# Nine constant product calls instead of twenty ahead of batch 0's transposes, with new orders on all engines

## The chip, the cores and the metric

The kernel runs on one core of one Trainium2 chip. The metric is device time in microseconds (us) of one execution; the lower the better. The core has five engines, each with its own list of instructions that it works off in order: TensorE (PE in the rows; PEld is its loading of weights), VectorE (DVE), ScalarE (ACT), GpSimd (POOL), and SyncE (SP), which here only issues transfers. They wait for one another through semaphores.

## The reference: one decoder layer

Four batches of 256 rows by 256 columns, float32, go through three blocks, each added to its input:

```
x = x + attn(layernorm(x))       # q, k, v = 256x256 products; rotary on q, k; 16 heads of 16;
                                 # linear attention in chunks of 128 with a decay per head;
                                 # rms norm; product with Wo
x = x + xattn(layernorm(x), ctx) # kv = ctx Wk' + b; sim = (p kv) kv'; norm; softmax -> 256x256
x = x + ffn(layernorm(x))        # router: top 2 of 8 experts; expert e: 256x256 product We[e] + be[e]
```

## The kernel before, in words

Each batch is two tiles of 128 rows. The float32 products of the weights are done in three parts: each operand is split into a high part of fewer bits and a low rest, and high*high, low*high and high*low are summed (`split_product`, L1539). So every weight and every activation gets a copy to its high part (ScalarE, names ending in `_high`) and a subtraction for its low part (VectorE or GpSimd, names ending in `_low`).

The work is cut into small named functions, called with the batch, the tile and the bank of PSUM (eight banks of 128x512 float32; 0 to 3 are `low` in the rows, 4 to 7 `high`). For each engine the calls stand in one long list, written out, with the waits between them; an engine can't go past a wait. There are no loops over batches; the four batches are interleaved in these lists. The loads are issued by SP in one fixed list: x of batch 0, the three parts of the weights of q, k and v, x of batches 1 and 2 with the constants, decay and ctx among them, x of batch 3, small weights, Wo, the experts' weights w_e in two halves of 1 MB, gamma and beta, the router's w_r, and last the experts' bias b_e, in three loads of 8 rows each:

```
def load_b_e():
    for k in range(3):
        sp.dma_start(b_e[32 * k:32 * k + E], be).then_inc(s_be, 16)
```

ScalarE copies it with `b_e_high` (L549), which waits for all three.

What TensorE does first: constant products of a zero tile, whose results nothing reads (L1544, `keep_clock(k, n)`: k calls into bank n); then the transposes of batch 0, `x_T(0)` (L1549), for which ScalarE and VectorE make the centred halves of x (`x0_shift` L581, `x0_centre` L914); more constant products; and the first product of q and k for batch 0's second tile in three pieces, as its operands become ready: `first_high` (L1680), `first_weight_low` (L1684), `first_low` (L1688). Then follow, per batch, `qk_product` and `v_product` (both L1539), `qk_T` (L1586), `scores` (L1593), `state_product` (L1601), `attend` (L1610, L1614), `project` (L1628), the cross attention (`kv_T`, `x1_T`, `pkv_product`, `similarity`) and, from about 70 us on, `router` (L1656), `gate_T` (L1662) and the `unit` products (L1539): two experts for one tile at a time; VectorE multiplies each expert's 128x256 with its gate and adds it to the output in `unit_add` (L1065), for the four `unit_one` products, which have one expert each, in `unit_one_add` (L1070).

Copies out of PSUM that the change moves on ScalarE: `x_high` (L574), `qk_out` (L589), `v_out` (L594), `q_out` (L602), `k_out` (L598), `w_e_high` (L553), `w_qkv_high` (L540), `x1_mean` (L624). On VectorE: `rotate_add` (L930), `small_low` (the low parts of b_e, L890, and of w_r, L891), `scores_decay` (L942), `state_mask` (L946). On GpSimd: `rotate_sin` (L443), `k_decay` (L449), `w_e_low` (L429).

Of the kernel before, what the change touches and what calls it, by code (L numbers as in the profile page):

```python
# [83 lines left out]
def decoder_layer(nc, x, ctx, wq, wk, wv, wo, rms_w, w_k, b_k, ln_gamma, ln_beta, wr, we, be,  # L84
                  consts, decay, out):
    with ExitStack() as stack:
# [238 lines left out]
        def _(sp):  # L325
# [85 lines left out]
        def _(pool):  # L411
# [40 lines left out]
            def rms_pow(b):  # L452
                power(rms_rs[b % 2], rms_ve[b % 2], s_rms_pow)
# [16 lines left out]
            rotate_sin(0)  # L470
            pool.wait_ge(s_wo, 48)
# [63 lines left out]
        def _(act):  # L535
# [200 lines left out]
            k_out(2, 4)
            act.wait_ge(s_attend, 3)
            v_out(3, 0, 6)
            act.wait_ge(s_q_decay, 3)
            q_out(2, 1, 4)  # L740
# [1207 lines left out]
```

## Time and profile before

| | |
|---|---|
| median of 3 runs | 131.57 us (131.4 to 132.08) |
| the profiled execution | 131.31 us, its span 129.5 us |
| TensorE busy | 123.8 us, 96% of the span |
| VectorE busy | 107.5 us, 83% |
| ScalarE, GpSimd busy | 64.3 us, 37.7 us |

The span runs from the first to the last instruction in the trace; the execution's own time is 1.8 us longer. Busy shares don't count waiting. Matmuls overlap: the length of one is more than the distance to the next, so a row's length is that of its first to its last instruction, ends included.

### The profile page before, as it was taken

To read this page: it belongs to the slowest core of one execution; us is meant where nothing else is said; L and a number is where in the kernel's file an instruction comes from. 1 tells how busy PE (TensorE), PEld (TensorE's weight loads), DVE (VectorE), ACT (ScalarE), POOL (GpSimd) and SP (SyncE) were. 2 spreads that over 40 slices of the span, in tenths; PEclk is the share of its full clock that TensorE was granted. 3 is DMA by queue.
4 is the path that set the end of the run, shared out by engine and by line. 5 is a ranking of instruction groups with operands and counts; after the bars stand their busy time and mean duration, and the time that the engine had idled before them with its cause. 6 is when DMAs were issued, how large, how long until landed. Compare 5 with 4: busy or idle time off the path is not lost.

```text
span 129.5 us, 2804 instructions
## 1 busy us (share of the span) xinstructions
PE 123.8 (96%) x1073; PEld 100.3 (77%) x1073; DVE 107.5 (83%) x320; ACT 64.3 (50%) x185; POOL 37.7 (29%) x50
## 2 busy tenths in 40 slices
PE   6999999987999999999999999999999999999991
PEld 6997889765788768777877787858888788887780
DVE  0588699299978669969997979998699999899893
ACT  3644999986232798735979563635261101100000
POOL 8012259999941200052072324030402000000000
PEclk9999999999999999999999999999999999999999
DMA  3999995000000000000000000011000010100103
GB/s 101 338 414 261 256 362 163 1 3 0 8 0 5 0 0 5 0 5 0 0 5 0 0 0 0 0 47 44 0 0 0 0 41 0 46 0 3 41 0 122
DMA packets 8109, 7.34 MB, mean 57 GB/s; under 512 B 2312, under 2 KB 7968, under 8 KB 7968
## 3 DMA queue, kind: packets, MB, share of 16 engines
q1 hardware_dynamic: 7952, 7.11, 17.5%
q8 instruction: 8, 0.13, 0.4%
q10 hardware_dynamic: 144, 0.07, 0.3%
q14 instruction: 5, 0.04, 0.1%
HBM read 6.12 MB, written 1.05 MB: 55 GB/s over the span
## 4 chain that ended last, share of the span: by engine, by line
PE 67%; DVE 10%; SPq 9%; DMA 8%; ACT 2%; issue 2%; DVEq 0%
PE high L1539 20%; PE low L1539 16%; DMA w_e<-in_L_ffn_We 8%; PE high L1610 6%; PE low L1593 5%; PE high L1628 5%; DVE probs L942 4%; SPq L327 3%; PE high L1549 3%; DVE xin L1065 3%; PE low L1645 1%; DVE xin L1070 1%; PE high L1656 1%; PE high L1638 1%; PE low L1656 1%
## 5 line engine op out<-in xcount | busy, mean ns | idle before, releaser
L942 DVE TENSOR_TENSOR probs<-low,dec 128x1024 f32<-128x1024 f32 x16 | 19.0, 1217 | 2.9 <-PE low L1593 2.9
L1065 DVE SCALAR_TENSOR_TENSOR xin<-low,gate_x,xin 128x256 f32<-128x256 f32 x32 | 15.1, 479 | 0.5
L1065 DVE SCALAR_TENSOR_TENSOR xin<-high,gate_x,xin 128x256 f32<-128x256 f32 x28 | 13.3, 480 | 0.8 <-PE high L1539 0.4
L1539 PE MATMUL high<-w_e_hi,h3T_hi 128*128 128x512 f32 (+1 forms) x36 | 11.1, 390 | 0.0
L429 POOL TENSOR_TENSOR w_e_lo<-w_e,w_e_hi 128x512 fp32r<-128x512 f32 x8 | 11.1, 1419 | 0.0
L1539 PE MATMUL low<-w_e_hi,h3T_hi 128*128 128x512 f32 x32 | 10.7, 415 | 0.0
L1539 PE MATMUL high<-w_e_lo,h3T_hi 128*128 128x512 f32 (+1 forms) x36 | 10.4, 371 | 0.0
L1539 PE MATMUL high<-w_e_hi,h3T_lo 128*128 128x512 f32 (+1 forms) x36 | 10.4, 370 | 0.0
L1610 PE MATMUL high<-probs,vpad 128*32 128x128 f32 x256 | 9.4, 276 | 1.0 <-DVE state L946 0.9
L1539 PE MATMUL low<-w_e_lo,h3T_hi 128*128 128x512 f32 x32 | 10.1, 396 | 0.0
L1539 PE MATMUL low<-w_e_hi,h3T_lo 128*128 128x512 f32 x32 | 10.1, 396 | 0.0
L462 POOL TENSOR_TENSOR x<-x,mean 128x512 f32<-128x512 f32 x4 | 4.3, 1068 | 18.2 <-DVE eps_sim L968 18.2
L1593 PE MATMUL low<-qx,kT 32*128 32x256 f32 x128 | 9.2, 400 | 0.1
L1544 PE MATMUL high<-busy 128*128 128x128 f32 x52 | 8.1, 326 | 1.1 <-DVE busy L880 1.1
L1610 PEld LDWEIGHTS high<-probs,vpad 128*32 128x32 f32 x256 | 6.6, 109 | 2.9 <-DVE state L946 1.3
L1539 PE MATMUL high<-w_qkv_hi,xT_hi 128*128 128x256 f32 (+1 forms) x30 | 8.3, 359 | 0.3 <-POOL w_qkv_lo L433 0.3
L1544 PEld LDWEIGHTS high<-busy 128*128 128x128 f32 x52 | 7.8, 241 | 1.1 <-DVE busy L880 1.1
L443 POOL TENSOR_TENSOR rot_b<-qk,cst 128x256 f32<-128x256 f32 x8 | 6.6, 841 | 6.3 <-ACT qk L589 6.3
L1539 PE MATMUL high<-w_qkv_lo,xT_hi 128*128 128x256 f32 (+1 forms) x30 | 7.6, 335 | 0.0
L1539 PE MATMUL high<-w_qkv_hi,xT_lo 128*128 128x256 f32 (+1 forms) x30 | 7.6, 334 | 0.0
L1539 PEld LDWEIGHTS high<-w_e_hi,h3T_lo 128*128 128x128 f32 x36 | 6.5, 188 | 1.3
L1539 PEld LDWEIGHTS high<-w_e_lo,h3T_hi 128*128 128x128 f32 x36 | 6.5, 188 | 1.3
(194 smaller groups left out, 295.4 us busy)
## 6 DMA issues: line engine op xcount, KB each, us to landing
w_e<-in_L_ffn_We SPq DMA_DIRECT2D x2, 1024.0 KB, 7.7
xin<-in_x SPq DMA_DIRECT2D x4, 256.0 KB, 5.0
dec<-in_decay SPq DMA_DIRECT2D x1, 1024.0 KB, 7.3
out<-xin SPq DMA_DIRECT2D x8, 128.0 KB, 1.7
w_qkv<-in_L_attn_Wq SPq DMA_DIRECT2D x1, 256.0 KB, 3.4
w_qkv<-in_L_attn_Wk SPq DMA_DIRECT2D x1, 256.0 KB, 4.4
w_qkv<-in_L_attn_Wv SPq DMA_DIRECT2D x1, 256.0 KB, 4.7
cin<-in_ctx SPq DMA_DIRECT2D x1, 256.0 KB, 7.9
```

The costliest lines, as they stand in the source:

```text
L327: sp.dma_start(xin[b][:], x[b].rearrange("(t p) d -> p t d", p=P)).then_inc(s_x[b], 16)
L429: gp.tensor_tensor(w_e_lo[:, c, cols], w_e[:, c, cols], w_e_hi[:, c, cols].bitcast(F32), ALU.subtract).then_inc(s_w_e_low, 1)
L443: o = gp.tensor_tensor(rot_b[b % 2][:, :, :, a, :], v[:, :, :, 1 - a, 0:ROT], sin[:, :, a, :].unsqueeze(2).to_broadcast([P, TILES, 2 * H, ...
L462: gp.tensor_tensor(x1[b][:], x1[b][:], mean3[b][:].unsqueeze(2).to_broadcast([P, TILES, D]), ALU.subtract).then_inc(s_x1_centre, 1)
L942: ve.tensor_tensor(probs[:, t, i, :], low[:, 2 * i:2 * i + 2, :].rearrange("p a n -> p (a n)"), dec[:, i, :], ALU.mult).then_inc(s_scores_ ...
L1065: ve.scalar_tensor_tensor(out=xin[b][:, t, :], in0=bank(n)[:, (e % 2) * D:(e % 2 + 1) * D], scalar=gate_x[b % 2][:, t, e:e + 1], in1=xin[b ...
L1539: mm = pe.matmul(dst, a[:, c, a_cols], w[:, c, b_cols], start=(n == 0 and c == 0), stop=(n == 2 and c == KC - 1))
L1544: pe.matmul(bank(n)[:, 0:P], busy[:], busy[:], start=True, stop=True)
L1549: mm = pe.transpose(bank(n)[:, c * T + t * P:c * T + (t + 1) * P], src[:, t, c * P:(c + 1) * P], ident)
L1593: mm = pe.matmul(low[:, r, g * 2 * P:(g + 1) * 2 * P], kT[b % 2][rows, t, g, :], qx[b % 2][rows, t, g, :, :], start=True, stop=True)
L1610: mm = pe.matmul(at[32 * q:32 * q + 32, t, g, :], vpad[b % 2][:, t, g * 8 + q * 2 + par, :], pr[:, t, q // 2, q % 2, g, par, :], start=(pa ...
L1628: mm = pe.matmul(bank(n)[:, t * D:(t + 1) * D], a[b % 2][:, t, g, :], w[:, g, :], start=(k == 0 and g == 0), stop=(k == 2 and g == GROUPS ...
```

## The change

`keep_clock(20, 7)` ahead of `x_T(0)` becomes `keep_clock(9, 7)`, and `keep_clock(6, 6)` behind it `keep_clock(2, 6)`. No other instruction is added or taken away. All engines' lists are put in a new order, with other PSUM banks and the waits that go with it; only the list of loads stays. Batch 1 is the first in the cross attention and the experts, where it was batch 0. The core of the diff (SP, GpSimd, ScalarE, VectorE, TensorE; twelve columns of indentation left out):

```diff
-sp.wait_ge(s_unit_add, 14)
+sp.wait_ge(s_unit_add, 24)
+store(0, 1)
+sp.wait_ge(s_unit_add, 29)
+store(1, 0)
+sp.wait_ge(s_unit_add, 31)
 store(0, 0)
-sp.wait_ge(s_unit_add, 16)
-store(0, 1)
-sp.wait_ge(s_unit_add, 27)
+sp.wait_ge(s_unit_add, 32)
 store(1, 1)
-sp.wait_ge(s_unit_add, 32)
-store(1, 0)
-sp.wait_ge(s_unit_add, 52)
...
 pool.wait_ge(s_qk_out, 2)
 pool.wait_ge(s_cst, 16)
 rotate_sin(0)
+pool.wait_ge(s_rotate_add, 1)
+k_decay(0)
 pool.wait_ge(s_wo, 48)
 w_o_scale()
 pool.wait_ge(s_qk_out, 4)
 rotate_sin(1)
-pool.wait_ge(s_rotate_add, 1)
-k_decay(0)
 pool.wait_ge(s_w_e_high, 1)
-w_e_low(0, 3)
+w_e_low(0, 1)
+pool.wait_ge(s_w_e_high, 2)
 w_e_low(0, 2)
-pool.wait_ge(s_w_e_high, 2)
-w_e_low(1, 0)
-w_e_low(1, 1)
+pool.wait_ge(s_w_e_high, 3)
+w_e_low(1, 3)
 pool.wait_ge(s_rotate_add, 2)
 k_decay(1)
-pool.wait_ge(s_w_e_high, 3)
+w_e_low(1, 2)
 w_e_low(0, 0)
-w_e_low(0, 1)
-pool.wait_ge(s_qk_out, 7)
+w_e_low(0, 3)
+pool.wait_ge(s_qk_out, 6)
 rotate_sin(2)
-pool.wait_ge(s_w_e_high, 4)
-w_e_low(1, 3)
-w_e_low(1, 2)
+w_e_low(1, 1)
+w_e_low(1, 0)
+pool.wait_ge(s_rotate_add, 3)
+k_decay(2)
...
 act.wait_ge(s_wqkv[2], 16)
 w_qkv_high(2)
+act.wait_ge(s_qk_product, 1)
+qk_out(0, 1, 5)
 act.wait_ge(s_x_stats, 2)
 x_centre(1)
-act.wait_ge(s_v_product, 1)
-v_out(0, 0, 7)
-act.wait_ge(s_qk_product, 1)
-qk_out(0, 1, 6)
-act.wait_ge(s_x_T, 2)
-x_high(1, 5)
+act.wait_ge(s_qk_product, 2)
+qk_out(0, 0, 7)
 act.wait_ge(s_x_stats, 3)
 x_centre(2)
-act.wait_ge(s_qk_product, 2)
-qk_out(0, 0, 4)
+act.wait_ge(s_v_product, 1)
+v_out(0, 0, 5)
+v_out(0, 1, 5)
+act.wait_ge(s_x_T, 2)
+x_high(1, 7)
+act.wait_ge(s_x_T, 3)
+x_high(2, 6)
 act.wait_ge(s_ctx_T, 1)
-ctx_out(6)
-act.wait_ge(s_x_T, 3)
-x_high(2, 5)
-v_out(0, 1, 7)
+ctx_out(4)
+act.wait_ge(s_qk_T, 2)
+k_out(0, 0)
+q_out(0, 0, 0)
 act.wait_ge(s_x_stats, 4)
 x_centre(3)
 act.wait_ge(s_qk_product, 3)
 qk_out(1, 1, 4)
-act.wait_ge(s_w_o_scale, 1)
-w_o_high()
+act.wait_ge(s_q_decay, 1)
+q_out(0, 1, 0)
 act.wait_ge(s_qk_product, 4)
 qk_out(1, 0, 7)
+act.wait_ge(s_be, 48)
+b_e_high()
 act.wait_ge(s_we[0], 16)
+w_e_high(0, 0)
+act.wait_ge(s_qk_product, 5)
+act.wait_ge(s_k_decay, 1)
+qk_out(2, 0, 4)
 w_e_high(0, 1)
+act.wait_ge(s_we[1], 16)
+w_e_high(1, 1)
 act.wait_ge(s_v_product, 2)
 v_out(1, 1, 4)
-act.wait_ge(s_x_T, 4)
-x_high(3, 7)
 v_out(1, 0, 4)
-act.wait_ge(s_qk_T, 2)
-k_out(0, 0)
-q_out(0, 0, 0)
-act.wait_ge(s_we[1], 16)
-w_e_high(1, 0)
-act.wait_ge(s_q_decay, 1)
-q_out(0, 1, 0)
-act.wait_ge(s_qk_product, 5)
-act.wait_ge(s_k_decay, 1)
-qk_out(2, 0, 5)
 act.wait_ge(s_gb, 32)
 negate()
+w_e_high(1, 0)
+act.wait_ge(s_qk_product, 6)
+qk_out(2, 1, 6)
 act.wait_ge(s_wr, 16)
 w_r_high()
-act.wait_ge(s_be, 48)
-b_e_high()
-w_e_high(0, 0)
-act.wait_ge(s_qk_T, 4)
+act.wait_ge(s_q_decay, 2)
 k_out(1, 4)
-act.wait_ge(s_k_decay, 2)
-qk_out(3, 1, 7)
+q_out(1, 1, 4)
 q_out(1, 0, 4)
+w_o_high()
+act.wait_ge(s_v_product, 3)
+v_out(2, 0, 7)
...
+act.wait_ge(s_v_product, 4)
+v_out(3, 0, 7)
+v_out(3, 1, 7)
+act.wait_ge(s_residual1, 4)
+x1_mean(1)
 act.wait_ge(s_kv_T, 1)
-kv_out(0, 5)
-q_out(3, 1, 6)
-q_out(3, 0, 6)
-act.wait_ge(s_residual1, 2)
-x1_mean(0)
+kv_out(0, 3)
+act.wait_ge(s_qk_product, 8)
+qk_out(3, 1, 2)
...
+small_low()
+dve.wait_ge(s_x_high, 4)
+x_low(3, 4)
...
+dve.wait_ge(s_scores, 7)
+scores_decay(3, 1, 1)
+scores_decay(3, 1, 0)
...
-keep_clock(20, 7)
+keep_clock(9, 7)
 pe.wait_ge(s_x0_shift, 1)
 pe.wait_ge(s_x0_centre, 1)
 pe.wait_ge(s_ident, 16)
 x_T(0, 7)
-keep_clock(6, 6)
+keep_clock(2, 6)
 pe.wait_ge(s_x_high, 1)
-first_high(6)
+first_high(5)
 pe.wait_ge(s_w_qk_low, 2)
-first_weight_low(6)
+first_weight_low(5)
+pe.wait_ge(s_x_low, 1)
+first_low(5)
+qk_product(0, 0, 7)
+pe.wait_ge(s_qk_out, 1)
 pe.wait_ge(s_w_v_low, 1)
-pe.wait_ge(s_x_low, 1)
-v_product(0, 7)
-first_low(6)
-pe.wait_ge(s_x_centre, 1)
-x_T(1, 5)
-qk_product(0, 0, 4)
+v_product(0, 5)
+pe.wait_ge(s_qk_out, 2)
+x_T(1, 7)
+pe.wait_ge(s_x_centre, 2)
+x_T(2, 6)
 pe.wait_ge(s_ctx, 16)
-pe.wait_ge(s_qk_out, 1)
-ctx_T(6)
-pe.wait_ge(s_x_centre, 2)
-pe.wait_ge(s_x_low, 2)
-x_T(2, 5)
-pe.wait_ge(s_qk_out, 2)
-qk_product(1, 1, 4)
-pe.wait_ge(s_v_out, 2)
-qk_product(1, 0, 7)
-pe.wait_ge(s_qk_out, 3)
-v_product(1, 4)
-pe.wait_ge(s_qk_out, 4)
-x_T(3, 7)
+ctx_T(4)
 pe.wait_ge(s_rotate_add, 1)
 qk_T(0, 0, 0)
 qk_T(0, 1, 0)
-qk_product(2, 0, 5)
-pe.wait_ge(s_x_low, 4)
-qk_product(3, 1, 7)
-pe.wait_ge(s_v_out, 4)
-pe.wait_ge(s_k_decay, 1)
-state_product(0, 4)
+pe.wait_ge(s_ctx_out, 1)
+pe.wait_ge(s_x_low, 2)
+qk_product(1, 1, 4)
+qk_product(1, 0, 7)
+pe.wait_ge(s_qk_out, 3)
+pe.wait_ge(s_x_low, 3)
+qk_product(2, 0, 4)
 pe.wait_ge(s_q_out, 2)
 scores(0, 0)
-pe.wait_ge(s_state_mask, 1)
+pe.wait_ge(s_qk_out, 4)
+pe.wait_ge(s_k_decay, 1)
+state_product(0, 7)
 pe.wait_ge(s_qk_out, 5)
+v_product(1, 4)
+qk_product(2, 1, 6)
+pe.wait_ge(s_v_out, 4)
+pe.wait_ge(s_rotate_add, 2)
 qk_T(1, 0, 4)
 qk_T(1, 1, 4)
-qk_product(2, 1, 6)
-pe.wait_ge(s_qk_out, 6)
-state_product(1, 7)
 pe.wait_ge(s_scores_decay, 2)
 scores(0, 1)
-pe.wait_ge(s_state_mask, 2)
-attend(0, 0, 7)
+pe.wait_ge(s_qk_out, 6)
+attend(0, 0, 6)
+v_product(2, 7)
+pe.wait_ge(s_q_out, 4)
+pe.wait_ge(s_k_decay, 2)
+state_product(1, 5)
+x_T(3, 4)
+pe.wait_ge(s_scores_decay, 4)
+attend(0, 1, 6)
+scores(1, 1)
+pe.wait_ge(s_v_out, 6)
+pe.wait_ge(s_x_low, 4)
+qk_product(3, 0, 7)
+pe.wait_ge(s_rotate_add, 3)
+qk_T(2, 1, 4)
+qk_T(2, 0, 4)
 pe.wait_ge(s_qk_out, 7)
-qk_product(3, 0, 6)
-pe.wait_ge(s_q_out, 4)
+pe.wait_ge(s_k_decay, 3)
+state_product(2, 7)
...
+qk_product(3, 1, 2)
+pe.wait_ge(s_v_out, 8)
+pe.wait_ge(s_kv_centre, 3)
+kv_T(1, 7)
+pe.wait_ge(s_residual1, 4)
+x1_T(1, 6)
+pe.wait_ge(s_qk_out, 8)
+scores(2, 0)
...
+pe.wait_ge(s_gates, 1)
+gate_T(1, 2)
...
+unit(2, 3, 1, 7)
+pe.wait_ge(s_unit_add, 58)
+unit_one(3, 7, 1, 1)
```

Lines without a sign stand in both lists; between the parts shown the order is new as well. `x_stats`, `x_centre` and the q, k, v products of batch 0 come in nearly the same order as before; `v_product(3)` and `qk_product(3,1)` come far later (behind `project(1)`), `project(0)` and `project(1)` earlier.

## Rows read from the trace of the kernel before

**Rows 1.** The page, part 1: busy us of each engine, share of the span, instructions.

```profile
PE 123.8 (96%) x1073; PEld 100.3 (77%) x1073; DVE 107.5 (83%) x320; ACT 64.3 (50%) x185; POOL 37.7 (29%) x50
```

**Rows 2.** TensorE's timeline, 1 to 10: start, length (us), line, names, count.

```profile
1.05 6.56 PE L1544 MATMUL high<-busy 128*128 128x128 f32 x40 [1.05 <-DVE busy L880]
1.64 1.06 PE L1544 MATMUL high<-busy 128*128 128x128 f32 x4
4.99 0.61 PE L1544 MATMUL high<-busy 128*128 128x128 f32 x4
7.45 0.60 PE L1549 MATMUL high<-cst,xc 128*128 128x128 f32 x4
9.14 0.72 PE L1680 MATMUL high<-w_qkv_hi,xT_hi 128*128 128x512 f32 x2
```

**Rows 3.** TensorE's timeline, 24 to 32; in brackets idle time ahead and its end.

```profile
24.44 1.15 PE L1593 MATMUL low<-qx,kT 32*128 32x256 f32 x16
...
28.44 0.71 PE L1601 MATMUL high<-vpad,kd 128*128 128x128 f32 x4 [0.44 <-ACT qk L589]
...
31.16 1.08 PE L1610 MATMUL high<-probs,vpad 128*32 128x128 f32 x32 [0.94 <-DVE state L946]
```

**Rows 4.** The timeline of all engines, 126.3 to 127.5.

```profile
126.34 0.40 PE L1539 MATMUL high<-w_e_lo,h3T_hi 128*128 128x256 f32 x2
126.34 1.06 DVE L1070 SCALAR_TENSOR_TENSOR xin<-high,gate_x,xin 128x256 f32<-128x256 f32 x2
```

**Rows 5.** ScalarE's timeline, 4.2 to 8.6.

```profile
4.50 0.51 ACT L581 ACTIVATE xc<-xin,x_nmean 128x256 f32<-128x256 f32 x1
...
6.18 0.62 ACT L540 CAST w_qkv_hi<-w_qkv 128x512 fp32r<-128x512 f32 x1 [0.66 <-DMA w_qkv<-in_L_attn_Wk]
8.08 0.59 ACT L574 CAST xT_hi<-high 128x512 fp32r<-128x512 f32 x1 [1.28 <-PE high L1549]
```

**Rows 6.** ScalarE's timeline, 22 to 26.

```profile
22.60 1.05 ACT L553 CAST w_e_hi<-w_e 128x1024 fp32r<-128x1024 f32 x1 [0.18 <-DMA w_e<-in_L_ffn_We]
...
25.46 0.42 ACT L549 CAST b_e_parts<-b_e 128x256 fp32r<-128x256 f32 x1
```

**Rows 7.** TensorE's timeline, 16 to 21: the first rows of four calls.

```profile
16.77 0.63 PE L1539 MATMUL high<-w_qkv_hi,xT_hi 128*128 128x512 f32 x2
...
18.17 0.39 PE L1539 MATMUL high<-w_qkv_hi,xT_hi 128*128 128x256 f32 x2
...
19.58 0.60 PE L1549 MATMUL high<-cst,xc 128*128 128x128 f32 x4
...
20.81 0.48 PE L1539 MATMUL high<-w_qkv_hi,xT_hi 128*128 128x512 f32 x1
```

**Rows 8.** SP's timeline: issues of loads.

```profile
15.87 0.53 SPq L364 DMA_DIRECT2D w_r<-in_L_ffn_Wr  x1
16.44 1.07 SPq L368 DMA_DIRECT2D b_e<-in_L_ffn_be  x3
```

**Rows 9.** Windows: busy us (instructions) of engines, clock, DMA share, GB/s.

```profile
20.50:20.75 0.25, 0.25 (x5) 0.25 (x3) 0.22 (x1) 0.25 (x2) 0.25 (x1) 1.00 1.18 280
...
22.75:23.00 0.25, 0.25 (x3) 0.19 (x1) 0.13 (x1) 0.25 (x1) 0.25 (x1) 1.00 0.04 2
```

**Rows 10.** Issues of loads: count, KB each, us from issue to landing.

```profile
w_r<-in_L_ffn_Wr SPq DMA_DIRECT2D x1, 8.0 KB, 7.6
```

**Rows 11.** The tile w_e, its two loads.

```profile
DMA to landing us min/median/max: 5.7/7.7/9.7
```

**Rows 12.** VectorE's timeline, 28 to 30.3.

```profile
28.04 1.24 DVE L890 TENSOR_TENSOR b_e_parts<-b_e,b_e_parts 32x256 fp32r<-32x256 f32 x1
29.29 1.15 DVE L891 TENSOR_TENSOR w_r_hi_lo<-w_r,w_r_hi_lo 128x16 fp32r<-128x16 f32 x1
```

**Rows 13.** The page, part 5: count, busy us, mean ns, idle before.

```profile
L942 DVE TENSOR_TENSOR probs<-low,dec 128x1024 f32<-128x1024 f32 x16 | 19.0, 1217 | 2.9 <-PE low L1593 2.9
```

**Rows 14.** Windows of 1 us behind the end; the clock is third from last.

```profile
131.00:132.00 1.00, 0.00 (x0) 0.00 (x0) 0.00 (x0) 0.00 (x0) 0.00 (x0) 0.83 0.00 0
```

More of the change, by code:

```diff
@@ L736, in _ @@
[L736 to L740, printed above, removed]
+            w_o_high()
+            act.wait_ge(s_v_product, 3)
+            v_out(2, 0, 7)
+            act.wait_ge(s_x_T, 4)
+            x_high(3, 4)
+            act.wait_ge(s_attend, 2)
+            v_out(2, 1, 7)
+            act.wait_ge(s_qk_product, 7)
+            qk_out(3, 0, 7)
+            act.wait_ge(s_qk_T, 6)
+            q_out(2, 1, 4)
@@ new lines, in _ @@
+            dve.wait_ge(s_x2_pow, 1)
+            gate_arg(1)
+            index_float(1)
+            dve.wait_ge(s_top_step, 5)
+            one_hot(1)
+            dve.wait_ge(s_gate_exp, 1)
+            gate_total(1)
+            dve.wait_ge(s_gate_step, 1)
+            gate_first(1)
+            dve.wait_ge(s_gate_step, 2)
+            gate_second(1)
+            dve.wait_ge(s_gate_second, 1)
+            gate_part(1)
+            dve.wait_ge(s_gate_step, 3)
+            gate_sum(1)
+            dve.wait_ge(s_softmax_exp, 3)
@@ L1532, in _ @@
[L1532 removed]
+            unit_one_add(3, 7, 1, 1)
         @block.tensor
@@ L1756, in _ @@
-            state_product(2, 5)
-            v_product(3, 6)
-            pe.wait_ge(s_scores_decay, 6)
-            scores(1, 1)
-            pe.wait_ge(s_state_mask, 3)
-            pe.wait_ge(s_v_out, 6)
-            qk_T(2, 1, 4)
-            pe.wait_ge(s_square_add, 1)
-            square_sum(0, 7)
-            qk_T(2, 0, 4)
-            pe.wait_ge(s_rms_var, 1)
-            attend(1, 0, 7)
-            pe.wait_ge(s_scores_decay, 8)
-            attend(1, 1, 7)
-            pe.wait_ge(s_v_out, 7)
@@ new lines, in _ @@
+            qk_T(2, 1, 4)
+            qk_T(2, 0, 4)
+            pe.wait_ge(s_qk_out, 7)
+            pe.wait_ge(s_k_decay, 3)
+            state_product(2, 7)
+            pe.wait_ge(s_scores_decay, 6)
+            scores(1, 0)
+            pe.wait_ge(s_state_mask, 3)
+            attend(1, 1, 7)
+            pe.wait_ge(s_att_low, 1)
+            project(0, 6)
+            pe.wait_ge(s_q_out, 6)
+            square_sum(0, 5)
+            pe.wait_ge(s_wx, 32)
+            w_ctx_T(4)
+            pe.wait_ge(s_scores_decay, 8)
@@ new lines, in _ @@
+            attend(1, 0, 7)
+            scores(2, 1)
+            pe.wait_ge(s_w_ctx_out, 1)
+            pe.wait_ge(s_rms_var, 1)
+            kv_product(4)
+            pe.wait_ge(s_att_low, 2)
+            square_sum(1, 7)
+            project(1, 6)
+            pe.wait_ge(s_rms_var, 2)
+            v_product(3, 7)
+            pe.wait_ge(s_kv_centre, 1)
+            kv_T(0, 3)
+            qk_product(3, 1, 2)
+            pe.wait_ge(s_v_out, 8)
+            pe.wait_ge(s_kv_centre, 3)
+            kv_T(1, 7)
@@ new lines, in _ @@
+            attend(2, 0, 4)
+            pe.wait_ge(s_rotate_add, 4)
+            qk_T(3, 0, 0)
+            qk_T(3, 1, 0)
+            pe.wait_ge(s_k_decay, 4)
+            state_product(3, 5)
+            pe.wait_ge(s_sim_scale, 2)
+            x1_T(0, 7)
+            pe.wait_ge(s_square_add, 3)
+            square_sum(2, 6)
+            pe.wait_ge(s_att_low, 3)
+            project(2, 4)
+            pe.wait_ge(s_rms_var, 3)
+            pe.wait_ge(s_x1T_out, 2)
+            pkv_product(0, 6)
@@ L1857, in _ @@
[L1857 to L1871 removed]
+            pe.wait_ge(s_h3_low, 1)
@@ new lines, in _ @@
+            router(1, 5)
+            pe.wait_ge(s_pkv_out, 3)
+            unit(1, 0, 0, 4)
+            pe.wait_ge(s_logits, 1)
+            unit(1, 1, 0, 5)
+            pe.wait_ge(s_scores_decay, 16)
+            attend(3, 0, 3)
+            attend(3, 1, 3)
+            pe.wait_ge(s_gates, 1)
+            gate_T(1, 2)
+            unit(1, 0, 1, 1)
+            pe.wait_ge(s_gateT_out, 1)
+            bias_product(1, 2)
+            pe.wait_ge(s_att_low, 4)
+            project(3, 7)
+            pe.wait_ge(s_bias_add, 2)
@@ new lines, in _ @@
+            x2_T(0, 2)
+            pe.wait_ge(s_square_add, 4)
+            square_sum(3, 3)
+            unit(1, 2, 0, 6)
+            pe.wait_ge(s_unit_add, 4)
+            similarity(2, 4, 5)
+            unit(1, 2, 1, 3)
+            pe.wait_ge(s_unit_add, 7)
+            x1_T(3, 6)
+            pe.wait_ge(s_unit_add, 8)
+            unit(1, 1, 1, 1)
+            pe.wait_ge(s_sim_scale, 6)
+            router(0, 5)
+            pe.wait_ge(s_x1T_out, 4)
+            pkv_product(3, 6)
+            unit(0, 1, 1, 4)
@@ L1872, in _ @@
+            pe.wait_ge(s_pkv_out, 4)
+            similarity(3, 6, 7)
+            pe.wait_ge(s_residual2, 6)
+            x2_T(2, 5)
+            unit(0, 0, 0, 2)
+            pe.wait_ge(s_gates, 2)
+            gate_T(0, 0)
+            pe.wait_ge(s_unit_add, 10)
+            unit(0, 1, 0, 1)
+            pe.wait_ge(s_gateT_out, 2)
+            bias_product(0, 0)
+            pe.wait_ge(s_unit_add, 12)
+            unit(0, 2, 1, 3)
             pe.wait_ge(s_sim_scale, 8)
-            unit(1, 1, 1, 1)
@@ L1895, in _ @@
+            unit(1, 3, 1, 2)
+            pe.wait_ge(s_unit_add, 26)
+            router(2, 4)
+            pe.wait_ge(s_unit_add, 29)
+            unit(2, 0, 0, 3)
+            pe.wait_ge(s_logits, 3)
+            router(3, 4)
+            unit_one(3, 6, 0, 0)
+            pe.wait_ge(s_logits, 4)
+            unit(3, 0, 1, 4)
+            unit(3, 1, 0, 1)
             pe.wait_ge(s_unit_add, 32)
+            gate_T(2, 2)
+            unit(3, 0, 0, 5)
+            pe.wait_ge(s_gates, 4)
             pe.wait_ge(s_gateT_out, 3)
-            bias_product(2, 6)
```

1011 lines of the change are left out of this document (442 added, 569 removed).

## Prediction, made before the change was run

> **What bounds the kernel now.** I read the page first. TensorE is busy 96% of the span [rows 1]; VectorE follows at 83%, the rest lies far below. A busy share alone proves nothing, so I followed TensorE's own timeline from first to last instruction. Its real work begins with `first_high` at 9.14 us [rows 2], and from about 10.6 on it shows a wait of some size in two places only: 0.44 us ahead of `state_product(1)` at 28.44 and 0.94 us ahead of `attend(0,0)` at 31.16 [rows 3]. The last product ends at 126.74, the last addition at 127.40 [rows 4], and a store follows. So the end is the start of the real work, plus a nearly fixed sum of products, plus TensorE's waits, plus a tail of about 3 us. The change leaves the products alone. It can move only the start and the waits, and I cost those.
>
> The profiled execution took 131.31 us (span 129.5), 0.26 under the median of the runs, 131.57. I sum against the profiled one and put the difference on the median.
>
> **The front: what is removed.** Twenty product calls are 40 passes [rows 2]. Early passes start 213 ns apart ((1.06 - 0.42)/3 over four of them, 0.42 being one pass's length, twice the start distance); from 4.99 they start 112 ns apart ((0.61 - 0.275)/3, by the same reasoning) [rows 2]. That is TensorE's step from 1.2 to 2.4 GHz after steady products from 1.05; the trace's clock column already reads 1.00 ahead of it, so I go by the distances. Nine calls, 18 passes at 213 ns, end near 4.9. What `x_T(0)` waits for, the shifted half of batch 0, is ready at 5.01 [rows 5]. So the transposes start near 5.05 instead of 7.45 and meet the higher clock. Their copy `x_high(0)` doesn't gain as much: ScalarE still has `w_qkv_high(1)` ahead of it, which waits for the load of Wk and ends at 6.80 [rows 5]. `x_high` then runs from 6.7 to 7.3 (8.08 to 8.67 before). With two calls instead of six behind the transposes, `first_high` starts at 7.4 against 9.14: 1.7 us gained at this point.
>
> **The front: what is added.** The new orders bring a wait. ScalarE now has `b_e_high` (a wait for three loads of b_e) and `w_e_high(0,0)` ahead of `qk_out(2,0)`, and TensorE's `v_product(1)` waits for `qk_out(2,0)`, with all its later work behind it. Before, the same copy of b_e stood later and ran at 25.46 without waiting [rows 6].
>
> When do the two engines get there? TensorE has, from 7.4 on and ahead of `v_product(1)`: five products of batches 0 to 2 (the first of them in three parts) at 1.40; `v_product(0)` 1.41; `x_T(1)`, `x_T(2)` and `ctx_T` at 0.44 (0.60 for four transposes, less the 0.16 by which the last one outlasts its pitch); `qk_T(0)` 0.8; `scores(0,0)` 1.1; `state_product(0)` 0.5 [rows 2, 3, 7]. The sum is 12.1 us. With some 1.5 us of waits (for the low parts of the weights, and for `rotate_add(0)`), it arrives at 21. ScalarE's last copy ahead of `b_e_high` is that of the fourth product, which ends near 18.5; it arrives at 19.6.
>
> When has b_e landed? No row shows it. Its loads are issued at 16.44, behind that of w_r at 15.87, on the same queue as the 2 MB of w_e [rows 8]. The loads' order is unchanged. From below: at 20.50 to 20.75 the transfers still move 280 GB/s [rows 9], so hardly before 20.75. From above: w_r, just ahead of it, lands at 15.87 + 7.6 = 23.5 [rows 10]; the same 7.6 from b_e's last issue (by 17.5) would be 25. Traffic dies out at 22.75 to 23.00 [rows 9]. I take 22.2, the middle between 20.75 and 23.5.
>
> The w_e loads show 5.7 and 9.7 us to landing [rows 11]: one of them ends late although the wide traffic is over. The Trainium skill (DMA: Bandwidth & Descriptors, "Why a DMA increments its semaphore by 16 and not by 1") says that a load counts as landed only when the slowest of the DMA engines it uses has finished, and that engines it doesn't use are counted at once. By that, eight short rows of b_e may miss a late engine and land near 22, or meet it and land near 23.5, which would put 1.3 us on the sum.
>
> From 22.2: `b_e_high` 0.42, `w_e_high(0,0)` 1.05 [rows 6], `qk_out(2,0)` 0.59 (as the copy of the same shape in [rows 5]), overlapping by 0.1: `v_product(1)` starts at 24.15. TensorE has then waited 3 us, and everything that was gained before is gone, since a load sets this moment. This is also the cover that hides any error in the front.
>
> How far is the old kernel at that time? At 24.44 it starts `scores(0,0)` [rows 3]. It has done all that the new one has done at 24.15 but this (1.1), and `v_product(1)` (1.41), `x_T(3)` (0.44) and one more product (1.40) besides: 2.1 us more. The new kernel is behind by 24.15 + 2.1 - 24.44 = **1.8 us**.
>
> **What comes back.** The two old waits, 0.44 and 0.94, and twice the 0.16 us by which a product outlasts its pitch (0.63 for two passes, at 1.40 for six [rows 7]), 1.7 us. In the new order `state_product(1)` stands far behind its `k_decay(1)`, and `attend(0,0)` behind `scores_decay` of a tile that was scored before the stall. I count the whole **1.7 us** as gained.
>
> **What else waits in the new orders.** I walked both orders to batch 1's gates and found five places where TensorE is early: `qk_product(3,0)` for `x_low(3)`, which VectorE has behind `small_low` (1.24 + 1.15 us before [rows 12]); `state_product(2)` for `k_decay(2)`, which GpSimd has behind the last two `w_e_low`; `scores(2,0)` for `qk_out(3,1)`, which ScalarE has behind `x1_mean(1)`; `scores(3,0)` for the two `scores_decay` of the tile before; `gate_T(1)` for VectorE's chain of gate steps. Each lies between nothing and one VectorE instruction of 1.22 us [rows 13], and behind each wait the later ones shrink, as the other engines catch up. I take about a quarter of that instruction at each, 0.3, **1.4 us** together; bounds 0 and, by half an instruction each, 3.
>
> From there to the end both orders keep TensorE on expert units, and the last unit is followed by one addition and a store as before: no difference counted. The stores are issued by SP in a new order; no engine waits for a store, SP has nothing else left, and the last store still follows the last addition.
>
> **Sum.** 1.8 - 1.7 + 1.4 = +1.5 us: 132.8 for an execution like the profiled one, **133.0** for the median. Bounds: with b_e at 20.75 and no later wait 1.8 - 1.45 - 1.7 = -1.35 (130.2); with b_e at 25 and the later waits at 3, 1.8 + 2.8 - 1.7 + 3 = +5.9 (137).
>
> **Rivals.**
> *Faster: the front's gain stays.* The point is b_e's landing: at 20.7 the sum is zero, and if it has landed by 19.4 the wait doesn't exist; `v_product(1)` then starts at 21.3 and the sum is 1.5 - 2.85 = -1.35, so 130.2. For it: no row dates b_e, and its three loads are small. Against it: 280 GB/s of other traffic up to 20.75, all issued ahead of it, and w_r's landing at 23.5. Fewer late waits than I count would add to it.
> *No change: the later waits don't arise.* VectorE and ScalarE stand idle during the 3 us and are ahead afterwards. 1.8 - 1.7 = +0.1 to +0.4: 131.8.
> *Slower still: the clock falls.* 3 us without a product is more than anything between the first and last product of the old trace (0.94). The granted clock fell once, to a mean of 0.83 of 131 to 132, over 4 us after the last product at 126.74 [rows 4, 14]. If it falls to 1.2 GHz in the wait and needs as long as at the start, 3.85 us at 213 ns, to return, 47% of that is lost: +1.8, 134.8. The point: a wait nearer 4 than 3 us, that is b_e at 23.2 or later.
> The Trainium skill (TensorE: Matmul & The Clock Gate, "HAM oscillation") says the same of an engine that waits for loads between bursts: it falls back to half rate and has to warm up again. No stretch of this trace shows it between products.
> *The nine calls don't hold the clock.* If the step to 2.4 GHz came later than 4.9, `x_T(0)` and the first products would run at 213 ns a pass, 2 us later at most. TensorE would reach `v_product(1)` at 23 instead of 21, still ahead of 24.15. It costs nothing, as long as b_e sets that moment, and is no case of its own.
>
> **How the numbers follow.** About 0.5% (0.66 us) is what a measurement of this kernel can tell from no change. Forecast 0.53, own range 132.0 to 134.2, with 0.04 of it inside 0.5%; clock falls 0.11; no change 0.16; faster 0.20. Slower: 0.49 + 0.11 = 0.60; same: 0.16 + 0.04 = 0.20; faster 0.20. The range reaches to 130.5, where half of the faster case lies below, and to 135.0, where some of the clock case lies above: under 2 in 10 outside.
>
> **What the new profile would show.** `x_T(0)` near 5.1 and `first_high` near 7.4. ScalarE idle ahead of `b_e_high`, some 2.5 us, and TensorE idle about 3 us ahead of `v_product(1)`, which starts at 24 to 25. No wait ahead of `state_product(1)`; five short ones later. TensorE's last product near 128. I am wrong if b_e lands by 21, or if TensorE runs without gaps from 25 to 75.

## The result, and the profile after

The changed kernel takes **134.50 us** (median of four executions, 133.71 to 134.81), the kernel before 131.82 beside it; the ratio is 1.0197, 95% interval 1.0142 to 1.0252. It is slower by 2.7 us. The profiled execution took 134.53 us with a span of 132.5; the profiled one of before took 131.31 with 129.5, so 3.2 us are to be found. Ratios, here and below, leave out executions that lie well above the fastest of the same kernel.

The page after: engines' busy time, and the clock granted to TensorE in 40 slices of the span.

```profile
PE 122.2 (92%) x1043; PEld 98.3 (74%) x1043; DVE 106.8 (81%) x320; ACT 63.6 (48%) x185; POOL 37.7 (28%) x50
...
PEclk9999999869999999999999999999999999999998
```

TensorE's share fell from 96% [rows 1] to 92%, and the clock has a dent in the eighth and ninth slice, 23 to 30 us. TensorE's timeline at the front:

```profile
1.05 4.21 PE L1536 MATMUL high<-busy 128*128 128x128 f32 x18 [1.05 <-DVE busy L875]
5.20 0.66 PE L1541 MATMUL high<-cst,xc 128*128 128x128 f32 x4
5.69 0.61 PE L1536 MATMUL high<-busy 128*128 128x128 f32 x4
7.47 0.73 PE L1672 MATMUL high<-w_qkv_hi,xT_hi 128*128 128x512 f32 x2 [1.17 <-ACT xT_hi L571]
```

`first_high` starts at 7.47 against 9.14 [rows 2]: the gain at the front is there, 1.67 us. ScalarE's timeline where its order is new:

```profile
18.78 0.62 ACT L586 COPY qk<-high 128x512 f32<-128x512 f32 x1
23.21 0.40 ACT L546 CAST b_e_parts<-b_e 128x256 fp32r<-128x256 f32 x1 [3.81 <-DMA b_e<-in_L_ffn_be]
23.53 1.04 ACT L550 CAST w_e_hi<-w_e 128x1024 fp32r<-128x1024 f32 x1
24.47 0.58 ACT L586 COPY qk<-high 128x512 f32<-128x512 f32 x1
```

ScalarE reaches `b_e_high` at 19.40 and stands 3.81 us until b_e lands. Before, this copy ran at 25.46 without a wait [rows 6]. SP issues the three loads at 17.19, where it was 16.44 [rows 8]:

```profile
17.19 1.07 SPq L368 DMA_DIRECT2D b_e<-in_L_ffn_be  x3
```

The chain of work that ended last, 18 to 30 us (start, length, what):

```profile
17.97 5.23 DMA b_e<-in_L_ffn_be
...
23.53 1.04 ACT w_e_hi L550
24.57 0.49 ACT qk L586
...
25.10 4.61 PE high L1531 x18
```

It goes from the last load of b_e, 5.23 us in flight, through three copies of ScalarE (that of b_e itself is in the rows left out) to `v_product(1)`. TensorE's timeline, from ahead of that wait to behind it:

```profile
20.91 0.71 PE L1593 MATMUL high<-vpad,kd 128*128 128x128 f32 x4
25.10 0.50 PE L1531 MATMUL high<-w_qkv_hi,xT_hi 128*128 128x256 f32 x2 [3.48 <-ACT qk L586]
...
26.08 0.63 PE L1531 MATMUL high<-w_qkv_hi,xT_hi 128*128 128x256 f32 x2
26.51 0.63 PE L1531 MATMUL high<-w_qkv_hi,xT_lo 128*128 128x256 f32 x2
...
29.55 1.03 PE L1578 MATMUL high<-cst,qk 128*128 128x128 f32 x8
```

Two things are to be seen: the wait of 3.48 us, and behind it products that follow each other at 0.43 us where the same shape took 0.23 (1.41 for six such rows, [rows 7]). The windows say why (the clock is third from last):

```profile
24.00:25.00 1.00, 0.00 (x0) 0.00 (x0) 0.50 (x1) 1.00 (x3) 0.36 (x1) 1.00 0.00 0
25.00:26.00 1.00, 0.90 (x6) 0.90 (x7) 0.00 (x0) 1.00 (x3) 0.93 (x1) 0.84 0.00 0
26.00:27.00 1.00, 1.00 (x7) 1.00 (x6) 0.00 (x0) 0.94 (x1) 0.93 (x1) 0.50 0.00 0
...
28.00:29.00 1.00, 1.00 (x3) 0.78 (x3) 0.00 (x0) 1.00 (x5) 1.00 (x2) 0.50 0.00 0
29.00:30.00 1.00, 1.00 (x8) 0.79 (x7) 0.00 (x0) 1.00 (x3) 1.00 (x2) 0.95 0.00 0
```

The clock went to 0.50, the 1.2 GHz level, and back, after TensorE had started to work again. Later TensorE is nearly dense. Only two waits are named from 30 us on:

```profile
37.94 0.71 PE L1531 MATMUL high<-w_qkv_hi,xT_hi 128*128 128x512 f32 x2 [0.24 <-DVE xT_lo L913]
...
64.75 1.15 PE L1585 MATMUL low<-qx,kT 32*128 32x256 f32 x16 [0.28 <-ACT qx L599]
```

and in windows (busy time of TensorE behind the window's length) small gaps show around `scores(2,0)` at 54.64, `scores(3,0)` at 68.41, and from 85 to 95:

```profile
54.00:57.00 3.00, 2.90 (x35) 1.97 (x34) 1.95 (x3) 3.00 (x13) 1.98 (x2) 1.00 0.02 5
...
66.00:70.00 4.00, 3.88 (x41) 2.62 (x40) 3.97 (x8) 2.47 (x9) 1.34 (x2) 1.00 0.00 0
...
85.00:95.00 10.00, 9.92 (x56) 7.28 (x55) 9.59 (x47) 4.72 (x19) 2.49 (x3) 1.00 0.01 2
```

The tail, all engines from 129 on: TensorE's last product starts 2.8 us later than before [rows 4], and the last addition ends 2.9 us later:

```profile
129.14 0.40 PE L1531 MATMUL low<-w_e_lo,h3T_hi 128*128 128x256 f32 x2
129.79 0.47 DVE L1065 SCALAR_TENSOR_TENSOR xin<-low,gate_x,xin 128x256 f32<-128x256 f32 x1
```

### The profile page after: what moved, and what is told of

The parts are those of the page before. It is cut to its first block, busy times and chain, and to the rows that moved or that the text cites. A ratio compares the mean times of both kernels' runs of the same rounds, so it can differ in the third digit from the quotient of the medians.

```text
span 132.5 us, 2740 instructions
## 1 busy us (share of the span) xinstructions
PE 122.2 (92%) x1043; PEld 98.3 (74%) x1043; DVE 106.8 (81%) x320; ACT 63.6 (48%) x185; POOL 37.7 (28%) x50
## 4 chain that ended last, share of the span: by engine, by line
PE 56%; DVE 14%; SPq 12%; ACT 8%; DMA 4%; issue 2%; POOL 1%; DVEq 0%; ACTq 0%
PE high L1531 20%; PE low L1531 16%; PE low L1585 4%; DMA b_e<-in_L_ffn_be 4%; SPq L327 4%; PE high L1620 2%; DVE xin L1060 2%; PE high L1602 2%; DVE z L974 2%; PE high L1648 2%; DVE probs L937 2%; SPq L360 1%; PE low L1602 1%; PE high L1578 1%; ACT z L621 1%
## 5 line engine op out<-in xcount | busy, mean ns | idle before, releaser
L1531 PE MATMUL low<-w_e_hi,h3T_hi 128*128 128x512 f32 (+1 forms) x38 | 12.5, 409 | 0.0
L1531 PE MATMUL low<-w_e_lo,h3T_hi 128*128 128x512 f32 (+1 forms) x38 | 11.5, 385 | 0.0
L1531 PE MATMUL low<-w_e_hi,h3T_lo 128*128 128x512 f32 (+1 forms) x38 | 11.5, 383 | 0.0
L1531 PEld LDWEIGHTS high<-w_qkv_hi,xT_hi 128*128 128x128 f32 x28 | 4.9, 209 | 5.1 <-ACT qk L586 4.0
L1531 PEld LDWEIGHTS low<-w_e_hi,h3T_lo 128*128 128x128 f32 x38 | 7.0, 188 | 1.5
L1531 PEld LDWEIGHTS low<-w_e_lo,h3T_hi 128*128 128x128 f32 x38 | 7.0, 189 | 1.5
L1585 PEld LDWEIGHTS low<-qx,kT 32*128 32x128 f32 x128 | 5.8, 184 | 2.5 <-issue 0.9
L1531 PEld LDWEIGHTS low<-w_e_hi,h3T_hi 128*128 128x128 f32 x38 | 6.1, 189 | 1.9 <-DVE xin L1060 0.8
L425 POOL TENSOR_TENSOR x_rs<-x_ve,nhalf 128x2 f32<-128x2 f32 x4 | 2.9, 716 | 14.6 <-DVE x_ve L989 14.6
L1602 PE MATMUL high<-probs,vpad 128*32 128x128 f32 x192 | 7.0, 275 | 0.0
```

Of the source, the lines that this page charges most:

```text
L425: gp.tensor_tensor(dst[:], src[:], nhalf[:], ALU.pow).then_inc(done, 1)
L1531: mm = pe.matmul(dst, a[:, c, a_cols], w[:, c, b_cols], start=(n == 0 and c == 0), stop=(n == 2 and c == KC - 1))
L1585: mm = pe.matmul(low[:, r, g * 2 * P:(g + 1) * 2 * P], kT[b % 2][rows, t, g, :], qx[b % 2][rows, t, g, :, :], start=True, stop=True)
L1602: mm = pe.matmul(at[32 * q:32 * q + 32, t, g, :], vpad[b % 2][:, t, g * 8 + q * 2 + par, :], pr[:, t, q // 2, q % 2, g, par, :], start=(pa ...
```

## The experiments

The theory: everything is lost in one place. ScalarE's copy of b_e, placed ahead of `qk_out(2,0)`, makes TensorE wait for the landing of b_e, and the clock falls behind that wait. The rivals: the nine calls themselves cost; the other new orders cost; something else lands at that moment.

**The copy of b_e moved late.** ScalarE's list; nothing else is touched:

```diff
-act.wait_ge(s_be, 48)
-b_e_high()
 act.wait_ge(s_we[0], 16)
 w_e_high(0, 0)
...
+act.wait_ge(s_be, 48)
+b_e_high()
 act.wait_ge(s_wr, 16)
 w_r_high()
```

> The changed kernel with ScalarE's copy of b_e moved from ahead of qk_out(2,0) to just ahead of w_r_high; the loads and every other order stay. Theory (TensorE waits for b_e's landing through that copy, and its clock falls behind the wait): v_product(1) starts as soon as qk_out(2,0) is done, near 21.4 us instead of 25.10, and no slow products follow; 3.7 us of waiting and 1.7 us of slow products go, 129.1 us if nothing else becomes late, 129 to 130.5 with the short waits that come back. Rival one (the other new orders make the loss, b_e only shows it): TensorE waits somewhere else by 35 us, 132 to 134.5. Rival two (something landing at the same time, w_e or w_r, takes b_e's place): v_product(1) starts at 24 or later, 133.5 to 134.5.

Measured: 129.21 us, ratio 0.9752 (0.9715 to 0.9790). Four executions took 128.60 to 129.23, one 131.52. One moved instruction takes 5.5 us off the changed kernel (134.50 to 128.97, the median of those four) and makes it 2.5% faster than the kernel before. Theory right, both rivals out. The execution of 131.52 is the profiled one. `v_product(1)` has no wait in it (its last row below), but its front shows a thing of its own (TensorE's timeline):

```profile
5.94 0.61 PE L1536 MATMUL high<-busy 128*128 128x128 f32 x4
8.17 0.73 PE L1672 MATMUL high<-w_qkv_hi,xT_hi 128*128 128x512 f32 x2 [1.61 <-ACT xT_hi L571]
...
10.63 1.06 PE L1531 MATMUL high<-w_qkv_hi,xT_hi 128*128 128x512 f32 x2
...
23.49 0.49 PE L1531 MATMUL high<-w_qkv_hi,xT_hi 128*128 128x256 f32 x2
```

The load of Wk came late (ScalarE stood until 7.01 for it, against 6.32 in the changed kernel), `x_high` with it, and the windows show the clock at 0.50 from 10 to 12:

```profile
9.00:10.00 1.00, 0.99 (x3) 0.69 (x4) 1.00 (x3) 0.00 (x0) 1.00 (x1) 0.67 0.95 390
10.00:11.00 1.00, 1.00 (x3) 0.78 (x3) 0.90 (x7) 0.13 (x1) 0.09 (x1) 0.50 1.06 361
```

**The loads of b_e issued early.** SP's list; ScalarE's order stays as changed:

```diff
+sp.wait_ge(s_clear, 1)
+load_b_e()
 load_w_o()
...
 load_w_r()
-sp.wait_ge(s_clear, 1)
-load_b_e()
```

> The changed kernel with SP issuing the three loads of b_e ahead of w_o instead of behind w_r; ScalarE's order stays as changed, with the copy of b_e ahead of qk_out(2,0). Theory: b_e lands by about 15 us, so the copy of b_e runs when ScalarE reaches it, near 19.6, and v_product(1) starts near 21.9, half a microsecond (the copy and its step) later than with the copy moved away: 129.5 to 131. Rival one (ScalarE's new order itself is the loss, not the landing): 132 or more. Rival two (the loads of w_o and w_e, 1.1 us later behind b_e, make new waits): ScalarE waits at w_e_high(0,0) until 20.4, 131 to 132.

Measured: ratio 0.9839 (0.9778 to 0.9900); 129.46, 130.53 and 131.22 us, and 131.58 in a fourth execution. ScalarE's and TensorE's timelines:

```profile
19.25 0.46 ACT L546 CAST b_e_parts<-b_e 128x256 fp32r<-128x256 f32 x1
20.96 1.04 ACT L550 CAST w_e_hi<-w_e 128x1024 fp32r<-128x1024 f32 x1 [1.26 <-DMA w_e<-in_L_ffn_We]
```

```profile
22.55 0.50 PE L1531 MATMUL high<-w_qkv_hi,xT_hi 128*128 128x256 f32 x2 [0.93 <-ACT qk L586]
...
26.50 1.09 PE L1578 MATMUL high<-cst,qk 128*128 128x128 f32 x8 [0.86 <-ACT vpad L591]
```

The copy runs when ScalarE reaches it, so it was the landing and not the instruction that cost. In this execution the waits of rival two are there as well: w_e, issued behind b_e now, lands later, ScalarE waits for it twice, and TensorE has two waits of 0.9 us. The clock of this execution, 131.22 us, is 1.00 all through.

**The wait filled.** TensorE's list; fifteen constant calls stand in the idle stretch:

```diff
+keep_clock(15, 6)
 pe.wait_ge(s_qk_out, 5)
 v_product(1, 4)
```

> The changed kernel with fifteen constant product calls (thirty passes, 3.4 us at the pace of 112 ns) put into TensorE's wait ahead of v_product(1); the wait for b_e stays. Theory (two separate prices, the wait and the clock): v_product(1) still starts at 25.1, the granted clock stays at 1.00 from 25 to 30, and the products behind run at full pace: 1.7 us less than the changed kernel, 132.8 us. Rival one (the slow products have another cause than the idle stretch, for instance loads that land at the same time): still half pace behind 25, 134.5. Rival two (ScalarE and VectorE use the slow time to get ahead, and faster products meet new waits): 133.5 to 134.5.

Measured: 132.32 us, ratio 1.0030 (0.9993 to 1.0066), ten executions. TensorE's timeline and a window:

```profile
20.85 3.51 PE L1536 MATMUL high<-busy 128*128 128x128 f32 x30
25.42 0.50 PE L1531 MATMUL high<-w_qkv_hi,xT_hi 128*128 128x256 f32 x2 [1.06 <-ACT qk L586]
...
28.34 1.04 PE L1578 MATMUL high<-cst,qk 128*128 128x128 f32 x8
```

```profile
26.00:27.00 1.00, 1.00 (x11) 1.00 (x10) 0.00 (x0) 1.00 (x2) 0.85 (x2) 1.00 0.00 0
```

`v_product(1)` starts even later than in the changed kernel, and still the kernel gains. From there to `qk_T(1)` are 28.34 - 25.42 = 2.92 us, against 29.55 - 25.10 = 4.45: the fallen clock costs **1.5 us**. The profiled executions differ by as much (133.06 and 134.53); the ratios, 1.0197 over 1.0030, say 2.2, with intervals that leave 1.3 to 3.1. Both rivals are out. The rest up to the kernel with the copy moved, 132.28 (median of the nine executions in the ratio) to 128.97, is the wait and whatever else the moved copy changes: 3.3 us, against 3.48 for the wait in its row. The clock's price is shown by this run, the wait's is the remainder.

**Twenty and six calls in the new orders.**

```diff
-keep_clock(9, 7)
+keep_clock(20, 7)
...
-keep_clock(2, 6)
+keep_clock(6, 6)
```

> The changed kernel with the old numbers of constant calls, twenty and six, in all new orders. Theory (b_e's landing sets when v_product(1) starts): first_high starts near 9.1 instead of 7.47, v_product(1) still at 25.1; TensorE's wait is 1.7 us shorter, about 1.8. If the clock falls in a wait of that length too, the time is that of the changed kernel, 134.5; if it holds, the time is 1.7 us less, 132.8, though more work is done ahead. Rival (the nine calls are the part that costs, through the clock at the front): time comes back at the front and the wait keeps its length, 133 or less with slow products still behind 25. Rival two (the front's gain was kept until the end): 136.

Measured: 132.04 and 132.30 us at a mean clock of 1.000 and 0.997, 134.19 and 134.82 at 0.987 and 0.984; too few of a kind for a ratio. TensorE's timeline in the execution of 132.30:

```profile
9.96 0.71 PE L1672 MATMUL high<-w_qkv_hi,xT_hi 128*128 128x512 f32 x2
...
24.70 0.51 PE L1531 MATMUL high<-w_qkv_hi,xT_hi 128*128 128x256 f32 x2 [1.12 <-ACT qk L586]
```

The front starts 2.5 us later than with nine calls, and the end isn't later: b_e sets the moment. With a wait of 1.12 us the clock stayed. That it fell behind the wait in the other two executions is likely from their mean clocks, but they have no trace.

**The copy of b_e late, twenty and six calls.** Both edits above together.

> The changed kernel with the copy of b_e moved late (as in the run of that edit alone, 128.6 to 129.2 us where the clock held) and the old numbers of constant calls, twenty and six. Theory (with b_e out of the way, the start of the real work is carried to the end): first_high near 9.1 instead of 7.47, and the whole of it 1.6 us longer, 130.5 to 130.9. Rival (w_e's landing at 21 to 22.3 sets v_product(1), so that the front's gain is not worth its length): 129.2 to 129.8. Both expect no fall of the clock.

Measured: 131.28 us, ratio 0.9961 (0.9932 to 0.9991), ten executions. That is 2.3 us above the same kernel with nine calls (128.97); `first_high` starts at 9.55 in the profile, 2.1 us later than the 7.47 of the changed kernel. So with b_e out of the way the front is carried to the end, and the rival is out; it is somewhat more than expected, since the constant calls themselves took longer here (6.97 us for forty passes, against 6.56 in [rows 2]).

**Nine calls in the old orders.** The kernel before, with the two counts of calls alone.

> The kernel before with nine and two constant calls and nothing else changed. ScalarE of the kernel before waits 0.18 us for w_e at 22.60 ahead of the copies that scores(0,0) needs. Theory one (a load sets that moment in the old orders too): the front's gain of 1.6 us is used up by a longer wait there, 131.3 to 131.9. Theory two (w_e's copy isn't what TensorE waits for; it has other products to do first): 129.8 to 130.6. If the clock falls at the front with so few calls, 2 us more in single executions.

Measured: 130.75 us, ratio 0.9896 (0.9830 to 0.9963), so about 1.0 us of gain by the medians; theory two comes nearer, theory one is out. TensorE's timeline:

```profile
7.61 0.74 PE L1680 MATMUL high<-w_qkv_hi,xT_hi 128*128 128x512 f32 x2 [0.98 <-ACT xT_hi L574]
8.79 0.73 PE L1684 MATMUL high<-w_qkv_lo,xT_hi 128*128 128x512 f32 x2 [0.44 <-DVE w_qkv_lo L883]
9.93 0.39 PE L1539 MATMUL high<-w_qkv_hi,xT_hi 128*128 128x256 f32 x1 [0.40 <-POOL w_qkv_lo L433]
...
27.79 0.71 PE L1601 MATMUL high<-vpad,kd 128*128 128x128 f32 x4 [0.56 <-ACT qk L589]
...
30.52 1.08 PE L1610 MATMUL high<-probs,vpad 128*32 128x128 f32 x32 [0.94 <-DVE state L946]
```

Of 1.5 us at the front two waits for the low parts of the weights, 0.84 together where the old front had one of 0.3, take back a third; the two waits of [rows 3] are still there. Fewer calls are a gain by themselves, not a cost.

**Six calls behind the transposes, the copy of b_e late.** `keep_clock(2, 6)` becomes `keep_clock(6, 6)`, to fill the idle stretch ahead of `first_high`.

> The changed kernel with the copy of b_e moved late, nine calls ahead of batch 0's transposes and six instead of two behind them. In one execution with two, the load of Wk was late (ScalarE waited for it until 7.01 us), TensorE stood idle 1.61 us ahead of first_high, and its clock read 0.50 from 10 to 12 us; that execution took 131.52 us, the others 128.6 to 129.2. Theory (the short idle stretch right behind the first products lets the clock fall): four more calls fill up to 0.9 us of that stretch, no execution shows a clock of 0.5 from 10 to 12 us, median 128.8 to 129.3. Rival (the fall comes from elsewhere): single executions of 131.5 still. Rival two (the calls run at 1.2 GHz and push first_high back by up to 0.8 us): 129.8 to 130.2.

Measured: 129.02 us, ratio 0.9781 (0.9729 to 0.9833), executions from 128.83 to 129.25, mean clock 0.997 to 1.000. TensorE's timeline:

```profile
6.03 2.05 PE L1536 MATMUL high<-busy 128*128 128x128 f32 x12
7.84 0.72 PE L1672 MATMUL high<-w_qkv_hi,xT_hi 128*128 128x512 f32 x2
...
20.75 0.71 PE L1593 MATMUL high<-vpad,kd 128*128 128x128 f32 x4
21.22 0.49 PE L1531 MATMUL high<-w_qkv_hi,xT_hi 128*128 128x256 f32 x2
```

The idle stretch is gone and `v_product(1)` follows `state_product(0)` without a wait. That this keeps the clock from falling in every execution four can't show; they agree with it. It is as fast as with two calls, and beats both kernels. Beside the run with twenty and six calls, `first_high` starts 1.71 us earlier (7.84 and 9.55) and TensorE's last product 1.66 us earlier (123.85 and 125.51): the front's gain reaches the end.

**The copy of b_e early in the old orders.** The kernel before; `b_e_high` and its wait ahead of `w_e_high(0,1)`. VectorE's `small_low` gets a wait for `w_r_high` of its own, which the old place of `b_e_high` had made needless.

> The kernel before with ScalarE's copy of b_e moved from behind w_r_high to ahead of w_e_high(0,1), at 18.85 us; twenty constant calls, loads and all other orders as before. Theory (this copy alone makes the loss, wherever the engine's order puts it ahead of b_e's landing): ScalarE waits from 18.9 to 22.2 or later, its copies for scores(0,0) come 3 us or more later, TensorE stands idle about 3 us between 20 and 28; 134.3 without a fall of the clock, 136 with one. Rival (the old orders have enough other products ahead of what ScalarE makes): 131.8 to 132.5.

Measured: 134.86 us, ratio 1.0216 (1.0147 to 1.0285); 134.62 to 134.97, and 136.77 once. ScalarE's and TensorE's timelines:

```profile
23.00 0.41 ACT L549 CAST b_e_parts<-b_e 128x256 fp32r<-128x256 f32 x1 [3.06 <-DMA b_e<-in_L_ffn_be]
```

```profile
25.98 0.73 PE L1540 MATMUL high<-w_qkv_hi,xT_hi 128*128 128x512 f32 x2 [2.52 <-DVE xT_lo L918]
```

The same copy does the same harm in the old orders, about 3 us, by another way: ScalarE's `x_high(3)` comes late, then VectorE's `x_low(3)`, then TensorE. The clock fell behind this wait too (windows of the same execution, 134.97 us):

```profile
28.00:29.00 1.00, 0.77 (x7) 0.48 (x10) 0.43 (x1) 1.00 (x3) 1.00 (x1) 0.50 0.00 0
```

Two others, at a mean clock of 1.000, took 134.62 and 134.75; they have no trace, so why a held clock made them hardly shorter stays open.

## Why the prediction was right or wrong

The direction and the mechanism were right: a load that the new orders put ahead of TensorE's work. The forecast was 132.8 for an execution like the profiled one, and 134.53 came; two steps were mis-sized, and a rival came true on top of the forecast. The median, 134.50, lies above the 132.0 to 134.2 of the forecast's own case and is reached only with that rival.

- **The front.** `first_high` forecast at 7.4, measured 7.47. Right. TensorE's arrival ahead of `v_product(1)`: 21 forecast, 25.10 - 3.48 = 21.62 measured; ScalarE's at `b_e_high`: 19.6 forecast, 19.40 measured.
- **The landing of b_e: wrong by 1.0 us.** I took 22.2, the middle of 20.75 and 23.5; it came at 23.2. In the other three profiles where ScalarE waited for b_e it was 22.81, 23.00 and 23.53. The nearest row was that of w_r, of the same size class, one place ahead on the same queue, at 23.5 [rows 8, 10]; the bound from below came from traffic of other loads, which isn't like b_e. The middle gave that bound a weight that it hadn't earned. Part of the miss is another: I took the issue from the old trace, 16.44 [rows 8], and SP came to it 0.75 us later here, at 17.19, from the same list. In the four traces with this wait a later issue goes with a later landing: 16.57 and 22.81, 16.69 and 23.00, 17.19 and 23.2, 17.58 and 23.53. The first of them, issued nearly as in the old trace, is 0.6 above my 22.2; so by these rows some 0.6 us of the miss would be the choice of the middle and 0.4 the later issue. Why SP was later, no run shows. `v_product(1)` started at 25.10 instead of 24.15.
- **The clock: the step that failed.** I gave its fall a chance of 0.11, and put the point at b_e landing at 23.2 or later. It landed there, and the clock fell. Its price, 1.8, measured 1.5 by rows. That its 134.8 is within 0.3 of the measured time is luck in part: it adds the clock to a sum with b_e at 22.2, and with its own condition, 23.2, it would have said 135.8. The chance hung on the landing, and was too small because the landing was put too early. The point itself, a wait nearer 4 than 3 us, didn't hold either: the clock fell behind 3.48 here and behind 2.52 with the copy early in the old orders, so the 3 us of the forecast could have been enough. The Trainium skill (TensorE: Matmul & The Clock Gate, "HAM oscillation") describes an engine that waits for loads between bursts and starts the next at half rate. The trace agrees on the fall, 0.50 from 26 to 29, and not on its moment: the first two rows behind the wait, from 25.10 to 25.67, still ran at full pace.
- **What comes back.** Forecast 1.7. No wait stands ahead of `state_product(1)` or `attend(0,0)`: that part was right. The size isn't measured by itself. The kernel with the copy moved late and six calls is 1.73 us faster than the old orders with nine (129.02 and 130.75), which still have both waits, but that is a net of all that differs, the 0.84 of waits at the old front among it.
- **The later waits: mis-sized.** Five of 0.3 us, 1.4 together. Between 36 and 95 us TensorE's gaps add up to 0.24 + 0.10 + 0.28 + 0.12 + 0.08 = 0.82; the old kernel had 0.13 of its own there. TensorE was early for `x_low(3)` and ahead of the two `scores`, by 0.1 to 0.24; `state_product(2)` and `gate_T(1)` had no wait, and one for `q_out` wasn't foreseen. The net is 0.7: the other engines had caught up, as the second rival said, but not wholly.
- **The sum again**, with what was measured: at 25.10 the lag is 25.10 + 2.1 - 24.44 = 2.8; 2.8 + 1.5 - 1.7 + 0.7 = 3.3, and 3.2 came. The agreement is luck in part: the sum counts TensorE's lag, and TensorE's last product ended 2.8 us late (129.54 and 126.74); the other 0.4 came behind it, half in the trace's tail and half outside the span. Half a microsecond of the sum isn't to be found in TensorE's rows, and where it went stays open. The misses on the landing and the clock, 1.0 and 1.5, went one way, that on the later waits, 0.7, the other.
- **The faster rival** had its condition right: with b_e landed in time it gave 130.2, and the run with the early loads took 129.46 to 131.22. With the copy moved instead, so that w_e isn't delayed, it is 129.2.
- **Nine calls that don't hold the clock.** I said that this costs nothing as long as b_e sets the moment. With b_e out of the way one execution took 131.52 against 129.0, with the clock down from 9 to 13 us. The late load of Wk, which put `first_high` at 8.17, has its share in these 2.5 us; how much, no run shows.

## What to carry to other kernels

Behind a copy that waits for a load stands everything else in that engine's order; date the load by the row of its nearest like on the same queue, not by the middle between two bounds, and allow for its issue to move. When a wait of TensorE is costed, the fall of its clock belongs to it: here 1.5 us on top of 3.5, and it fell behind 2.5 us as well. And a gain at the front is only worth something if no load sets a later moment: the same nine calls were worth 2.3 us or nothing, by the place of one 0.4 us instruction.

## What the runs showed of the hardware

- The clock fell after TensorE had started again, not in the idle stretch: 1.00 from 24 to 25, 0.84 and 0.50 behind it, and back between 29 and 30. With the copy early in the old orders it was 1.00 from 26 to 27, behind a wait that ended at 25.98, then 0.75, and 0.50 from 28 on.
- At the front it fell once behind an idle stretch of 1.61 us that followed slow early products, while the changed kernel's 1.17 us at the same place left it at full level.
- The step to 2.4 GHz isn't at the same moment in every execution: forty early passes took 6.56 [rows 2], 6.97, 7.37 and 7.57 us in four kernels with the same twenty calls.
- The last of three loads of 8 KB was 5.2 us in flight behind 2 MB on their queue. Issued ahead of the 2 MB, the three had landed by 19.25, when ScalarE came for them, and the halves of the 2 MB took 7.0 and 10.2 us from issue to landing instead of 6.4 and 8.8.
